# Rotation tables made on a quarter of the columns and repeated through DRAM, and two buffers for the rounded keys

**Profiler page.** The page is one execution under the profiler, slowest core; times in us unless marked ns, Lnnn a source line. Parts: engine busy times, 40 slices in busy tenths (PEclk is TensorE's granted clock), DMA queues, the critical chain, the costliest instruction groups (busy, mean ns, idle before and its releaser), DMA issues. The chain is left out here.

```text
span 1260.5 us, 22249 instructions
## 1 busy us (share of the span) xinstructions
PE 1085.7 (86%) x7511; PEld 889.1 (71%) x7512; DVE 707.5 (56%) x1390; ACT 530.1 (42%) x1481; POOL 583.7 (46%) x866
## 2 busy tenths in 40 slices
PE   6887899999676999999999999875588888898883
PEld 5776678888565888888888888664476666666661
DVE  5975767663467788888888887457511111111110
ACT  4310321120266777777777777042322222222220
POOL 6430354353577666666666666100534343444441
PEclk9988899999778999999999999987599999999997
DMA  8332463538648674757567530789656767676764
GB/s 283 134 101 94 157 166 91 144 100 174 177 118 201 134 173 113 185 126 183 140 149 170 125 118 35 297 322 330 188 117 141 159 139 159 138 154 142 145 154 67
DMA packets 90929, 196.73 MB, mean 156 GB/s; under 512 B 8352, under 2 KB 49824, under 8 KB 89248
## 3 DMA queue, kind: packets, MB, share of 16 engines
q1 hardware_dynamic: 77312, 146.37, 40.8%
q0 software_dynamic: 13536, 49.29, 18.4%
HBM read 132.71 MB, written 62.91 MB: 155 GB/s over the span
## 5 line engine op out<-in xcount | busy, mean ns | idle before, releaser
L899 POOL TENSOR_SCALAR a_prob<-a_prob,a_inverse 128x256 f32<-128x256 f32 x512 | 240.7, 489 | 164.7 <-DVE a_inverse L911 164.7
L857 ACT ACTIVATE a_prob<-a_s,a_neg_max 128x256 f32<-128x256 f32 x512 | 236.1, 474 | 73.0 <-DVE a_neg_max L983 71.9
L1510 PE MATMUL e_g<-gu,e_x_t 128*128 x752 | 155.1, 360 | 11.3 <-issue 9.0
L1510 PEld LDWEIGHTS e_g<-gu,e_x_t 128*128 128x128 f32 x752 | 140.7, 193 | 31.8 <-issue 31.3
L805 PE MATMUL a_t<-ident,a_prob 128*128 128x128 f32 x1024 | 139.5, 281 | 24.0 <-POOL a_prob L899 23.6
L983 DVE TENSOR_REDUCE a_neg_max<-a_s 128x4 f32<-128x1024 f32 x128 | 152.9, 1194 | 6.7 <-PE a_s L794 6.7
L1472 POOL DMA_INDIRECT out<-e_y,e_token_now x47 | 75.4, 1605 | 162.2 <-DMA out<-e_y,e_token_now 150.6
L805 PEld LDWEIGHTS a_t<-ident,a_prob 128*128 128x128 f32 x1024 | 117.2, 144 | 31.2 <-POOL a_prob L899 29.8
L835 PE MATMUL a_o<-a_w_hi,a_c_hi 128*128 128x512 f32 x256 | 112.1, 438 | 4.7 <-DVE a_x L931 4.2
L1584 DVE COPY e_y<-e_y 128x512 f32<-128x512 f32 x47 | 32.5, 692 | 133.8 <-PE e_y L1526 130.4
L528 PE MATMUL q_q<-rounded,q_w_hi 128*128 128x512 f32 (+1 forms) x256 | 102.5, 400 | 2.4 <-DVE q_x_lo L564 2.4
(11 more groups left out here) (194 smaller groups left out, 1985.4 us busy)
## 6 DMA issues: line engine op xcount, KB each, us to landing
rounded<-q_scr SPq DMA_DIRECT2D x128, 256.0 KB, 5.4
gu<-gu SPq DMA_DIRECT2D x8, 1792.0 KB, 17.1
kv_raw<-ctx_t SPq DMA_DIRECT2D x16, 512.0 KB, 7.0
space<-x SPq DMA_DIRECT2D x16, 512.0 KB, 5.2
q_scr<-q_q_hi SPq DMA_DIRECT2D x32, 256.0 KB, 2.7
q_scr<-q_q_lo SPq DMA_DIRECT2D x32, 256.0 KB, 3.3
rounded<-k_scr SPq DMA_DIRECT2D x32, 256.0 KB, 8.7
a_x<-x SPq DMA_DIRECT2D x8, 1024.0 KB, 7.7
```

Of the source, the lines that this page charges most:

```text
L857: e = act.activation(prob[:, n % RING, r, :], ps_s[n % 2][:, r, :], ACT.Exp, bias=neg_max[:, n % RING, r:r + 1], accum_out=total[:, n % RI ...
L899: e = pool.tensor_scalar(prob[:, n % RING, r, :], prob[:, n % RING, r, :], inverse[:, n % RING, r:r + 1], 1.0, ALU.mult, ALU.mult)
L1510: mm = pe.matmul(ps_g[par][:].rearrange("p a b -> p (a b)"), x_t[par][:, k, :], gu[:, k, bass.ds(e * G, G)], start=k == 0, stop=k == KC - 1)
```

**Timings so far.**

| | us |
|---|---|
| median of 3 runs (lowest to highest) | 1265.11 (1264.37 to 1265.86) |
| the profiled execution's own time | 1262.24 |
| its span | 1260.5 |
| PE busy in the span | 1085.7 (86%) |
| DVE busy | 707.5 (56%) |
| POOL busy | 583.7 (46%) |
| ACT busy | 530.1 (42%) |

**Computes.**

```python
x = x + attention(layernorm(x), ctx, ctx, position_ids, Wq, Wk, Wv, Wo)   # 8 x 256 tokens, width 1024
x = x + experts(layernorm(x), gate, up, down)

emb = concatenate((position_ids * inv_freq, position_ids * inv_freq))     # head size 32
q = q * cos(emb) + rotate_half(q) * sin(emb)                              # 32 heads
k = k * cos(emb) + rotate_half(k) * sin(emb)                              # 8 heads
```

**Modification.** The angles and the two tables are made once for each of the 32 rows of a head: partition group i of 32 holds the tokens of quarter i, so the tiles `angle` and `turns` are 128x512 in place of 128x2048. Both sines wait for both sets of angles and write in place. SyncE then stores the two small tables to DRAM (32x2048 each) and, after both stores, loads them into `sin` and `cos` with eight loads of 256 KB, each repeated over the four partition groups; these come after the loads of `x` and `wq` and before those of block 2. `k_hi`, `k_lo` and the semaphore `k_out` become two each, by the parity of the block, so that a block waits only for the stores of two blocks before. In the query stage the tiles `other` and `left` are placed before `w_hi`, and DVE waits for the key stores before its loop.

```diff
@@ -85,15 +85,18 @@
         PAIRS = KC // 2
 
 
-        k_hi, k_lo = sb("k_hi", [P, 2, BLK], F32R), sb("k_lo", [P, 2, BLK], F32R)
+        k_hi = [sb(f"k_hi{i}", [P, 2, BLK], F32R) for i in range(2)]
+        k_lo = [sb(f"k_lo{i}", [P, 2, BLK], F32R) for i in range(2)]
         raw = sb("raw", [P, RING, 2, BLK])
         w_hi = sb("w_hi", [P, KC, 2 * KVD], F32R)
         w_lo = sb("w_lo", [P, KC, 2 * KVD], F32R)
         c_hi = [part.rearrange("p (k t) -> p k t", k=KC)
                 for part in (keep["hi"][:, :KC * BLK], keep["hi"][:, KC * BLK:])]
         c_lo = [sb(f"c_lo{i}", [P, KC, BLK], F32R) for i in range(2)]
-        angle = sb("angle", [P, NT])
-        turns = sb("turns", [P, NT])
+        PARTS = P // HD
+        PART = NT // PARTS
+        angle = sb("angle", [P, PART])
+        turns = sb("turns", [P, PART])
         pos = turns[:].bitcast(I32)
         freq = sb("freq", [P, 1])
         sign = sb("sign", [P, 1])
@@ -108,6 +111,8 @@
         w_hi_done, w_lo_done, c_hi_done, c_lo_done = (sem(n) for n in ("w_hi_done", "w_lo_done", "c_hi_done", "c_lo_done"))
         table_step, angles_done, tables_done = sem("table_step"), sem("angles_done"), sem("tables_done")
         v_ready, v_free, k_ready, k_free = sem("v_ready"), sem("v_free"), sem("k_ready"), sem("k_free")
+        tables_out = sem("tables_out")
+        tables_in = [sem(f"tables_in{i}") for i in range(PARTS)]
         rope_step, split_done, k_out = sem("rope_step"), sem("split_done"), keep["k_out"]
         cos, sin = keep["cos"], keep["sin"]
         ctx_t, wkv = io["ctx_t"], io["wkv"]
@@ -130,10 +135,10 @@
                 def load(i, source, column):
                     sp.dma_start(raw[:, i, :, :], source[:, column].rearrange("(c p) t -> p c t", p=P)).then_inc(raw_in[i], 16)
 
-                def load_block(blk):
+                def load_block(blk, first=False):
                     for j in range(PAIRS):
 
-                        if isinstance(blk, int):
+                        if first:
                             sp.wait_ge((w_lo_done, c_lo_done)[j % 2], PAIRS // 2 + j // 2 + 1)
                         else:
                             sp.wait_ge(c_lo_done, (blk - 1) * PAIRS + j + 1)
@@ -147,27 +152,43 @@
                         sp.wait_ge(c_lo_done, j - PAIRS // 2 + 1)
                     load(slot(j, "first"), ctx_t[2 * j * P:(2 * j + 2) * P, :], slice(0, BLK))
                     if j == PAIRS // 2 - 1:
-                        sp.dma_start(pos, io["pos"].partition_broadcast(P)).then_inc(pos_in, 16)
+                        for i in range(PARTS):
+                            sp.dma_start(pos[i * HD:(i + 1) * HD, :], io["pos"][bass.ts(i, PART)]
+                                         .partition_broadcast(HD)).then_inc(pos_in, 16)
                         sp.dma_start(freq[:], io["freq"]).then_inc(small_in, 16)
                         sp.dma_start(sign[:], io["sign"]).then_inc(small_in, 16)
 
-                def store_keys(blk):
+                def pass_tables():
+
+                    sp.wait_ge(tables_done, 2)
+                    for table, small in enumerate((angle, turns)):
+                        sp.dma_start(keep["table_scr"][table].rearrange("d (c t) -> c d t", c=PARTS),
+                                     small[:]).then_inc(tables_out, 16)
+                    sp.wait_ge(tables_out, 32)
+                    for i in range(PARTS):
+                        for table, full in enumerate((sin, cos)):
+                            sp.dma_start(full[:, bass.ts(i, PART)], keep["table_scr"][table, :, bass.ts(i, PART)]
+                                         .unsqueeze(0).broadcast_to([P // HD, HD, PART])).then_inc(tables_in[i], 16)
+
+                def store_keys(blk, half):
                     sp.wait_ge(split_done, blk * 4 + 4)
-                    for h, part in enumerate((k_hi, k_lo)):
+                    for h, part in enumerate((k_hi[half], k_lo[half])):
                         sp.dma_start(keep["k_scr"][h, :, bass.ts(blk, BLK)].rearrange("(c p) t -> p c t", p=P),
-                                     part[:].bitcast(F32)).then_inc(k_out, 16)
-
-                load_block(1)
+                                     part[:].bitcast(F32)).then_inc(k_out[half], 16)
+
+                load_block(1, True)
 
                 for t in range(TPB):
                     sp.dma_start(keep["x"][:, t, :], io["x"][t * P:(t + 1) * P, :]).then_inc(keep["x_in"][t], 16)
                 for c in range(WQ_RING):
                     sp.dma_start(keep["wq_raw"][:, c, :], io["wq"][c * P:(c + 1) * P, :]).then_inc(keep["wq_in"][c], 16)
-                with sp.Fori(2, NBLK) as blk:
-                    load_block(blk)
-                    store_keys(blk - 2)
-                with sp.Fori(NBLK - 2, NBLK) as blk:
-                    store_keys(blk)
+                pass_tables()
+                with sp.Fori(1, NBLK // 2) as pair:
+                    for half in range(2):
+                        load_block(pair * 2 + half)
+                        store_keys(pair * 2 + half - 2, half)
+                for half in range(2):
+                    store_keys(NBLK - 2 + half, half)
 
             @block.scalar
             def _(act):
@@ -191,10 +212,9 @@
                     arrived(act, j, "first")
                     act.copy(c_hi[0][:, 2 * j:2 * j + 2, :], raw[:, slot(j, "first"), :, :]).then_inc(c_hi_done, 1)
                 split_later(1, 1)
-                act.wait_ge(angles_done, 1)
-                act.activation(sin[:], angle[:], ACT.Sin, scale=sign[:, 0:1]).then_inc(tables_done, 1)
                 act.wait_ge(angles_done, 2)
-                act.activation(cos[:], turns[:], ACT.Sin).then_inc(tables_done, 1)
+                act.activation(angle[:], angle[:], ACT.Sin, scale=sign[:, 0:1]).then_inc(tables_done, 1)
+                act.activation(turns[:], turns[:], ACT.Sin).then_inc(tables_done, 1)
                 with act.Fori(0, NBLK // 2 - 1) as pair:
                     for half in range(2):
                         take_v(pair * 2 + half, half)
@@ -280,12 +300,13 @@
             @block.vector
             def _(dve):
                 dve.sem_inc(k_free, 4)
-                dve.sem_inc(k_out, 32)
+                for i in range(2):
+                    dve.sem_inc(k_out[i], 32)
                 for j in range(PAIRS):
                     dve.wait_ge(w_hi_done, j + 1)
                     dve.tensor_tensor(w_lo[:, 2 * j:2 * j + 2, :], raw[:, slot(j, "w"), :, :],
                                       w_hi[:, 2 * j:2 * j + 2, :].bitcast(F32), ALU.subtract).then_inc(w_lo_done, 1)
-                dve.wait_ge(pos_in, 16)
+                dve.wait_ge(pos_in, 16 * PARTS)
                 dve.wait_ge(small_in, 32)
                 count = [0]
 
@@ -309,7 +330,8 @@
                 step(dve.tensor_scalar(turns[:], turns[:], -1.0, float(np.pi / 2), ALU.mult, ALU.add))
                 dve.sem_inc(angles_done, 1)
                 normalize_block(dve, keep, 0)
-                dve.wait_ge(tables_done, 2)
+                for i in range(PARTS):
+                    dve.wait_ge(tables_in[i], 32)
                 with dve.Fori(0, NBLK // 2) as pair:
                     for half in range(2):
                         blk = pair * 2 + half
@@ -318,7 +340,7 @@
                             tok = bass.ts(blk, BLK)
                             dve.wait_ge(k_ready, n + 1)
                             if c == 0:
-                                dve.wait_ge(k_out, (blk + 1) * 32)
+                                dve.wait_ge(k_out[half], (pair + 1) * 32)
 
                             src = ps_k[half][c][:]
                             dve.tensor_tensor(left[:], src, cos[:, tok], ALU.mult).then_inc(rope_step, 1)
@@ -329,9 +351,9 @@
                             dve.wait_ge(rope_step, n * 4 + 3)
                             dve.tensor_tensor(k_rot[:], left[:], other[:], ALU.add).then_inc(rope_step, 1)
                             dve.wait_ge(rope_step, n * 4 + 4)
-                            dve.tensor_copy(k_hi[:, c, :], k_rot[:]).then_inc(split_done, 1)
+                            dve.tensor_copy(k_hi[half][:, c, :], k_rot[:]).then_inc(split_done, 1)
                             dve.wait_ge(split_done, n * 2 + 1)
-                            dve.tensor_tensor(k_lo[:, c, :], k_rot[:], k_hi[:, c, :].bitcast(F32),
+                            dve.tensor_tensor(k_lo[half][:, c, :], k_rot[:], k_hi[half][:, c, :].bitcast(F32),
                                               ALU.subtract).then_inc(split_done, 1)
                             dve.wait_ge(split_done, n * 2 + 2)
 
@@ -396,10 +418,10 @@
 
 
         q_hi, q_lo = sb("q_hi", [P, 2, BLK], F32R), sb("q_lo", [P, 2, BLK], F32R)
+        other, left = sb("other", [P, 2, BLK]), sb("left", [P, 2, BLK])
         w_hi, w_lo = sb("w_hi", [P, KC, D], F32R), sb("w_lo", [P, KC, D], F32R)
         x_hi = keep["hi"].rearrange("p (b k t) -> p b k t", b=2, k=KC)
         x_lo = sb("x_lo", [P, 2, KC, BLK], F32R)
```

(12 more changed lines are left out.)

**Effect.** Change in run time: +0.66%.

The changed kernel takes 1273.20 us (median of 4 runs, 1272.24 to 1274.54), the kernel before 1265.48 us beside it (1264.37 to 1266.09). The ratio is 1.0066, with a 95% interval of 1.0054 to 1.0079: slower by 7.7 us, where 19 us less were forecast.

A forecast was written before the change was run, and what follows sets the result against it. PE was taken to be held by DVE twice in the key stage. Blocks 2 and 3 starting at 58.6 end near 104.2, so the query stage starts near 105.4, 19 us less: 1246 us, 8 in 10 within 1241 to 1254.

The forecast's parts named there:

- the tables' trip through DRAM: Key stage: table stores and eight loads take about 12 us behind queued loads; tables arrive at 45 to 50 us.
- Block 2 is loaded some 12 us later than before, still early enough: Key stage: block 2's context comes some 12 us later behind the table transfers, without making PE wait.
- PE's blocks 2 and 3: Key stage: 47.5 us before; started at 58.6 they end at 106.2, or near 104.2 without the slow restart.
- The angles: DVE's work before normalizing and rotating: 27.5 us become about 7 with a quarter of the columns; sines ready near 33.5.
- The part on the key buffers: Key stage: two buffers remove DVE's 15.2 us of store waits; of PE's 8.4 us end wait about 1.2 stay.
- The sum behind the key stage: From the query stage on: all later stages keep their order and only shift, after a start 19 us earlier.
- The other side: Block 2: DRAM trip lasts past 78 us, context queued behind, no buffer gain, about 1270 us; slower given 0.03.

**Why the prediction was wrong.**

The forecast was 1246 us, from 1265; measured were 1273.2 us, a ratio of 1.0066 (1.0054 to 1.0079). The main cause is one step: the estimate that the tables' trip through DRAM takes about 12 us and ends at 45 to 50 us, before PE needs it at 58.6.

- **The trip took 37.4 us, not 12**, from the first store at 38.0 us to DVE's first rotation at 75.4. Stores and loads have 4 as their slowest dimension on the DRAM side, and while only they moved the DMA share was 0.26 at 96 to 102 GB/s in most stretches: 4 of 16 engines. With the loads recut to 32 rows each, as many and of the same size, the share was 1.00 and the kernel took 1256.5 us; with the stores recut too, 1252.3. So recutting the transfers alone takes back about 21 of the 27 us between forecast and result, and moving the context ahead of them alone 10 (1263.3 us). Both together take back all 27 (1246.6 us). The diff had it in plain sight, a broadcast with the repeats in front; the forecast counted bytes and issues and not engines. The Trainium skill says it in "DMA: Bandwidth & Descriptors", section "Why a DMA increments its semaphore by 16 and not by 1": the number of engines is the largest up to 16 that divides the slowest dimension of both sides. By that rule it is 4 here, and the trace agrees: share 0.26.
- **"Block 2 is loaded some 12 us later than before, still early enough" was wrong too.** Behind the tables the context was issued at 60.1 us (28.5 before), 32 us later, and its first part reached ACT at 75.8. PE's wait at block 2 grew from 9.9 to 20.6 us, and it was a wait for POOL's split of that context. Even with wide table transfers PE resumed only at 61.6 us and went on at POOL's pace; with the context ahead of them as well it resumed at 59.9, and the kernel took 1246.6 us in place of 1252.3.
- **PE's blocks 2 and 3 took 50.7 us (79.40 to 130.12), not 45.6.** The forecast began them at 58.6 and ended them near 104.2, taking off the slow restart because PE would not have stood still. PE began 21 us later and stood still for 20.6 us, so it restarted slowly after all: TensorE's granted clock was 0.50 of full speed (the 1.2 GHz level) from 64 to 84 us, most of it in the wait and the rest in the first 5 us of work, and then PE followed POOL's splits. These 5 us and the 21 make up the 26 us by which the query stage began late (131.2 us, forecast 105.4). With wide transfers behind the context the blocks took 45.2 us (59.87 to 105.03), so the term was right for the kernel it was meant for.
- **The angles took 16.3 us, not 7.** A quarter of the columns was taken for a quarter of the time. But most of the rows behind that estimate were operations beside POOL's, and those hardly shrank with the width: 3.3 us at 2048 columns, 2.5 to 2.6 at 512, where one with POOL at rest took 1.23 and 0.43. The sines were ready at 38.0 us and not at 33.5. (The forecast has ACT's table load end at 31.0 us; that is where it begins, and it ends at 32.3.) This alone cost 1 us at most: with the rest put right PE waited 0.97 us at block 2, and DVE 2.6 us for the tables.
- **The part on the key buffers held.** DVE's waits of 15.2 us for stores went, PE's wait at the stage's end fell from 8.4 to 1.1 us (1.2 forecast), and with the two pairs but the tables made as before the kernel took 1256.2 us, 8 us less than before. The gain was there; the tables' way cost about 17 us on top and hid it.
- **The sum behind the key stage held roughly.** 6.7 of the 10.0 us between the profiled spans lie ahead of the query stage. The other 3.3 come behind it, 2.5 of them in the last stage's waits for scattered rows, which vary by as much among kernels that differ only in the key stage. What sets that spread wasn't tried.
- **The other side was named and given too little.** The forecast described a trip that outlasts the start of block 2 with the context behind it, at 1270 us, and gave slower 3 in 100. Its mechanism is what happened (first rotation at 75.4 us, "past 78" in the text), with the buffers' gain kept rather than lost. That its 1270 lies near the measured 1273 is in part luck: it counts the buffers' 8 us as gone, and PE's loss at block 2 as that much smaller. A term that no row had priced, lay on the path and had 9 us of room was no ground for 95 in 100.

**What to carry to other kernels.**

Before a transfer is given a time, read the slowest dimension of both its sides: if it is small (here 4), put a large one in front (here the 32 rows) or cut the transfer so that it comes first: for the same bytes that took the engines' share from 0.26 to 1.00. The narrow transfers also delayed the wide ones queued behind them, so put what the fastest engine needs first, and ask of each inserted transfer what now stands behind it. An operation's time measured beside a busy neighbour doesn't scale with its width; take the row of the same operation with the neighbour at rest for the part that does.

**What the runs showed of the hardware.**

- At a share of 0.26, taken as four DMA engines, 96 to 102 GB/s moved, about 25 GB/s each. With each load filling 32 partitions, 202 to 238 GB/s moved at a share near 1.00, 13 to 15 GB/s for each of the sixteen, while loads over 128 partitions in the kernel before reached 365 GB/s at 0.96. So the recut made the loads little more than twice as fast and not four times. The Trainium skill's "SBUF — State Buffer", section "Door 1: The DMA port swizzle", has 32 partitions in a row reach 8 of 16 ports, with 189 GB/s at 1 MiB and about 218 at best. Over all of 48 to 58 us the loads moved 216 GB/s, which agrees, though the first 4 us show 238. None here tells the ports from another limit on that rate.
- SyncE itself was held while it issued: a load of the narrow kind took 0.5 us to issue at first and 5.81 us at worst, and the context's four loads took from 60.1 to 67.9 us. With the loads recut none of the first seven took over 0.42 us, and the eighth 1.75. That full queues held it is the likely reading; no run shows the queues.
- Beside POOL's split (2.6 to 2.7 us each) casts, TENSOR_SCALAR and TENSOR_TENSOR operations of DVE from SBUF to SBUF on 128x512 took 2.5 to 2.8 us in place of 0.43 or 0.69, and on four columns 2.3 us in place of 0.17 (in the kernel before and in the one with only the context moved ahead, beside splits of 2.4 us). At 2048 columns both took 3.3 us. That is about one POOL operation, whatever the width. Not every operation was held: in the kernel before, two BATCH_NORM_STATS2 took 1.24 us beside POOL as without it, and a TENSOR_TENSOR that reads the keys from PSUM 0.69. The Trainium skill's "SBUF — State Buffer", section "SBUF: two separate sides", calls the port pair that VectorE and GpSimd share an exclusive lock held for a whole instruction, and the trace agrees for the operations that were held.
